# Masked copies of a key half, one behind each of four exponentials instead of four in one block

**Profile.** How to read it: one execution, slowest core, us unless ns; L and a number is a source line. 1 busy time by engine, 2 the same in 40 slices (tenths; PEclk the granted TensorE clock), 3 DMA queues, 4 the chain that set the end, 5 groups by cost and what they waited for, 6 DMA issues and landing times.

```text
span 1306.2 us, 26191 instructions
## 1 busy us (share of the span) xinstructions
PE 1073.2 (82%) x6722; PEld 765.3 (59%) x6748; DVE 702.7 (54%) x1607; ACT 787.8 (60%) x1838; POOL 493.2 (38%) x915
## 2 busy tenths in 40 slices
PE   3568889999988999998898999999636836999990
PEld 3535455555555555555544788888514635888880
DVE  7776556666666666666663443334398931111114
ACT  3437677777777777777764455555465603555563
POOL 4068762222333222233232133333323773333343
PEclk9889999999999999999998999999857977999995
DMA  9911100000000000000014111111260112211116
GB/s 206 176 38 40 34 24 2 1 0 0 0 0 0 0 0 0 0 0 0 1 65 137 38 46 43 44 45 41 83 203 17 52 47 58 54 49 49 49 34 193
DMA packets 70862, 61.04 MB, mean 47 GB/s; under 512 B 7980, under 2 KB 61264, under 8 KB 70803
## 3 DMA queue, kind: packets, MB, share of 16 engines
q1 hardware_dynamic: 61494, 43.06, 13.7%
q0 software_dynamic: 8640, 16.93, 4.0%
q10 hardware_dynamic: 672, 0.36, 0.1%
HBM read 31.83 MB, written 29.41 MB: 47 GB/s over the span
## 4 chain that ended last, share of the span: by engine, by line
PE 64%; DVE 9%; POOL 7%; issue 7%; ACT 5%; SPq 4%; DMA 3%; ACTq 0%; POOLq 0%; DVEq 0%
PE psum L1322 11%; PE psum L1225 10%; PE psum L1341 9%; PE psum L1282 8%; POOL sorted_rows L1467 6%; PE psum L1211 5%; PE psum L1133 5%; DVE mpart L729 4%; PE psum L1135 4%; PE psum L1134 4%; PE psum L1305 3%; ACT kz L1008 2%; SPq L434 2%; PE psum L1285 2%; ACT pT L1040 2%
## 5 line engine op out<-in xcount | busy, mean ns | idle before, releaser
L729 DVE TENSOR_REDUCE mpart<-psum 128x4 f32<-128x512 f32 x576 | 358.2, 683 | 207.9 <-PE psum L1285 117.3
L1040 ACT ACTIVATE pT<-psum 128x512 f32<-128x512 f32 (+3 forms) x768 | 336.3, 502 | 150.1 <-PE psum L1341 142.5
L1341 PE MATMUL psum<-qm,kz 128*128 128x512 f32 (+2 forms) x768 | 293.9, 409 | 46.9 <-ACT pT L1040 44.3
L1544 POOL TENSOR_SCALAR_AFFINE_SELECT pT<-pT 128x128 f32<-128x128 f32 x512 | 149.9, 304 | 370.3 <-ACT pT L1040 366.1
L1491 POOL DMA_INDIRECT expert_rows<-yo,destf x142 | 137.8, 970 | 281.9 <-ACT yo L939 170.4
L1282 PE MATMUL psum<-kz,qs 128*128 128x512 f32 x576 | 230.8, 416 | 11.6 <-ACT qs L1011 9.0
L1341 PEld LDWEIGHTS psum<-qm,kz 128*128 128x128 f32 x768 | 142.5, 191 | 113.1 <-ACT pT L1040 85.0
L634 DVE TENSOR_TENSOR gl<-psum,gh 128x128 fp32r<-128x128 f32 x142 | 41.4, 291 | 229.2 <-ACT gh L914 229.2
L1322 PE MATMUL psum<-pT,Vs 128*32 128x512 f32 (+3 forms) x1536 | 151.6, 510 | 7.2 <-POOL pT L1544 7.2
L1467 POOL DMA_INDIRECT sorted_rows<-rows,slot_i x128 | 129.7, 1013 | 71.3 <-issue 36.2
L1282 PEld LDWEIGHTS psum<-kz,qs 128*128 128x128 f32 x576 | 108.2, 190 | 69.2 <-DVE mpart L729 31.5
(11 more groups left out here) (213 smaller groups left out, 1656.4 us busy)
## 6 DMA issues: line engine op xcount, KB each, us to landing
sorted_rows<-pad_rows SPq DMA_DIRECT2D x2, 4615.0 KB, 40.0
xg<-sorted_rows SPq DMA_DIRECT2D x142, 65.0 KB, 1.8
yback<-expert_rows SPq DMA_DIRECT2D x16, 512.0 KB, 7.4
wst<-in_W SPq DMA_DIRECT2D x4, 1024.0 KB, 6.0
expert_rows<-yo,destf POOLq DMA_INDIRECT x142, 2.2
xres<-in_x SPq DMA_DIRECT2D x4, 512.0 KB, 8.7
sorted_rows<-rows,slot_i POOLq DMA_INDIRECT x128, 2.3
vraw<-in_w SPq DMA_DIRECT2D x1, 2048.0 KB, 11.8
```

What stands on the lines that cost most here:

```text
L729: nc.vector.reduce_max(mpart[:, :, i, jt], psum[:, bank, :].rearrange("p (j k) -> p j k", j=HPG), AX).then_inc(sem("ring_vec"), 1)
L1040: nc.scalar.activation(pT[:, (g % 4) * HPG + j, 0:width], psum[:, bank, skip:skip + width], ACT.Exp, scale=HD ** -0.5).then_inc(sem("exp_d ...
L1341: nc.tensor.matmul(psum[:, 4 + (NB * n + u) % SCORES, 0:width + skip], kz[n % 2][:, j, jt * P:(jt + 1) * P], qm[n % 2][:, q0 - skip:q0 + w ...
L1544: nc.gpsimd.affine_select(out=blk, in_=blk, compare_op=ALU.is_ge, fill=0.0, base=0, pattern=[[1, P]], channel_multiplier=-1).then_inc(sem( ...
```

**Timings so far.**

- median of 3 runs: 1318.77 us (1314.87 to 1319.3)
- the profiled execution: 1307.92 us, its span 1306.2 us
- busy of the span: PE 1073.2 us (82%), DVE 702.7 (54%), ACT 787.8 (60%), POOL 493.2 (38%)
- exponentials, line 1040: x768, 336.3 us busy; ACT idle before them 150.1 us
- score products, line 1341: x768, 293.9 us busy; PE idle before them 46.9 us
- masked key copies, line 1008: x128, 77.7 us busy, from 68.8 to 645.9 us
- from 300 to 600 us of the span: PE waited 22.3 us, 23 times, for exponentials before score products; ACT waited 65.3 us, 62 times, for score products before exponentials

**Task.**

```python
q = split_heads(lora_linear(x, wq, aq, bq))
k = split_heads(lora_linear(x, wk, ak, bk))
v = split_heads(lora_linear(x, wv, av, bv))
scores = jnp.einsum('bhqd,bhkd->bhqk', q, k) / jnp.sqrt(jnp.float32(HEAD_DIM))
causal = jnp.tril(jnp.ones((S, S), dtype=bool))
scores = jnp.where(causal, scores, -jnp.inf)
attn = jax.nn.softmax(scores, axis=-1)
ctx = jnp.einsum('bhqk,bhkd->bhqd', attn, v)
```

**Modification.** The four masked copies of a key half no longer stand together. ScalarE makes the first behind one exponential and the other three behind the next three exponentials; the ring's bank is handed back after the fourth copy, as before. The two key units move two steps ahead in the list, from step 6 to 4 and from step 34 to 32, on every engine. Before the first turn (n < 0 in part) the copies of the front stay in one block, and in turn -1 there are no exponentials between them.

```diff
@@ ring_units
-                if u == 6 and nxt:
+                if u == 4 and nxt:
                     units.append((u, ("k", 1)))
...
-                if u == 34 and nxt2:
+                if u == 32 and nxt2:
                     units.append((u, ("k", 0)))
@@ stack_unit
+                    def head(j):
+                        return nc.scalar.activation(kz[m % 2][:, j, r], psum[:, bank, :], ACT.Copy,
+                                                    scale=cst[:, C_HEAD + j:C_HEAD + j + 1])
+                    if n >= -1:
+                        head(0)
+                        return head
                     for j in range(HPG):
-                        last = nc.scalar.activation(kz[m % 2][:, j, r], psum[:, bank, :], ACT.Copy,
-                                                    scale=cst[:, C_HEAD + j:C_HEAD + j + 1])
+                        last = head(j)
...
                 last.then_inc(sem("ring_sca"), 1)
+                return None
@@ body of ScalarE
+                    if opened is not None:
+                        head, j = opened
+                        last = head(j)
+                        opened = (head, j + 1) if j + 1 < HPG else None
+                        if opened is None:
+                            last.then_inc(sem("ring_sca"), 1)
                     for w, bank, idx in mine.get(u, ()):
-                        stack_unit(n, turn, w, bank, idx)
+                        assert opened is None
+                        head = stack_unit(n, turn, w, bank, idx)
+                        opened = (head, 1) if head is not None else None
```

More of the change, by code:

```diff
@@ L1025, in body @@
                 cn = Count(n, turn)
-                mine = {}
+                mine, opened = {}, None
                 for u, w in ring_units(n):
```

**Effect.** The kernel now needs 1.4% more time.

The changed kernel took 1337.78 us (median of 4 runs, 1334.62 to 1339.41) against 1319.03 us before: a ratio of 1.0145, 95% interval 1.0116 to 1.0175, some 19 us slower. The profiled execution has a span of 1337.6 us. The two profiled executions lie further apart than the medians, 31.5 us by their spans, as the one of the kernel before took 1307.92 us. ScalarE does the same 128 masked copies and 768 exponentials; the new thing on the page is TensorE's wait ahead of the ring products (line 1296, before 1282): 47.6 us, where it had been 11.6 us.

What follows compares the result with a forecast made beforehand. No engine was taken as full: ScalarE, TensorE and VectorE hold each other up through three score banks and a four-bank ring. About +0.4 us a turn over 15 turns, +6 us on 1319.03, gave 1325 us, range 1307 to 1337.

Steps and rivals of the forecast that it cites:

- the sum of the turn's waits: Attention turn: key half 1 at most +9 us in 15 turns, half 0 -0.3 to +0.4 us a turn, together about +6 us.
- TensorE's stall of 2.2 us behind the block of half 1: Key half 1: looks like a gain of 33 us in 15 turns, but ScalarE runs through it with unchanged work.
- The held bank stops TensorE at step 9: Key half 1: TensorE stops at step 9 instead of 10, restarts after the last copy, one more product to do, 0.22 us.
- At half 1 the transposes come straight behind score 4: Key half 1: transposes (0.60 us) directly follow score 4, its exponential takes 0.49 us, the first copy waits about 0.4 us.
- Half 0, -0.3 to +0.4 us a turn: Key half 0: block of 2.42 us hardly costs under the value products; interleaving holds its bank, frees some waits: -0.3 to +0.4 us.
- the next score comes behind that: Key half 0: interleaved from step 32, the bank is held over four products and the next score follows; no separate size.
- a gain from fewer waits of ScalarE: Key half 0: interleaving frees some of ScalarE's waits for VectorE-paced products; no separate size.
- The two halves together: Key halves 1 and 0 in the attention turn: about +0.4 us a turn, times 15, +6 us.
- The other side: Both halves: TensorE keeps ahead, ScalarE's 0.64 us wait and as much at half 0 vanish, 15 us less; faster by over 0.3%: 0.26.

**Why the forecast had the direction right, and the size wrong.**

The forecast was 1325 us, and it took 1337.78 us. Two steps of it failed: the sum of the turn's waits, +0.4 us, which measured 0.75 us, with key half 0 the worst of it (-0.3 to +0.4 us forecast, 0.55 us measured); and TensorE's clock, which stood nowhere in the sum and cost about as much again.

The main cause of the slower time is the ring's bank. Spread over four exponentials, the masked copies keep the key's PSUM bank until the fourth copy, past the point at which TensorE wants it for its fourth unit after the key; TensorE works in order, so that unit holds up the scores and transposes behind it. Held in this way with the copies still in one block, the kernel took 1333.60 us, 1.0164 of the kernel before, with 38.65 us for a turn in which the clock did not fall (an undisturbed turn; 37.88 us before); the changed kernel has 1.0145 and 38.63 us. With the copies spread over two exponentials, so that the bank comes back in time, it took 0.9982 and 37.66 us. Holding the bank does the harm, spreading the copies does none.

- **TensorE's stall of 2.2 us behind the block of half 1 looks like the gain, but ScalarE works through it: right.** TensorE's 2.21 us behind the block stood beside a ScalarE without a gap. The kernels that hand the bank back in time, with both blocks two steps earlier or in two pairs, gain 0.1 to 0.2 us a turn and nothing that the time shows (ratios 1.0000 and 0.9982), not the 33 us that 15 such stalls add up to. With the blocks moved the stall was 1.4 to 1.5 us, and the time did not follow.
- **The held bank stops TensorE at step 9, until the last copy of half 1 ends: right.** The product that takes the bank starts at 395.55, behind a copy that begins at 394.76 and takes 0.74 us, after 1.64 us of idle time.
- **At half 1 the transposes come straight behind score 4, and the first copy waits 0.4 us for them: wrong.** In the turns looked at ScalarE waited 0 to 0.18 us there, and with both blocks moved to the new places the turn was 0.1 to 0.2 us shorter, not longer. Moved and spread alone, half 1 lengthened the turn by 0.22 us, not 0.6 us.
- **Half 0, -0.3 to +0.4 us a turn: too low.** With half 0 alone moved and spread, the turn was 0.55 us longer and the time 1.0099 of the kernel before. The value products do not cover it: they end before the last copy, and then a product, a score, a masked product and the query transposes have to follow before ScalarE gets its next two inputs, waits of 0.84 and 0.33 us. The forecast named this queue ("the next score comes behind that") but set against it a gain from fewer waits of ScalarE that did not come.
- **The two halves together, +0.4 us a turn, +6 us: mis-sized.** It was 0.75 us a turn, some 11 us in 15 turns. The errors on the two halves partly cancelled, 0.4 us too much on half 1 and, from the middle of its range, 0.5 us too little on half 0. So the direction came in part by luck: most of the forecast loss was put on half 1, where little of it was, and hardly any on half 0, where most of it was.
- **The clock of TensorE: missing from the sum, the other step that failed.** Behind the stall of half 1 the granted clock fell from 1.00 to 0.51, that is from 2.4 to 1.2 GHz, for 3.4 us, in 10 of 14 turns against 3 before; seven more falls at 1.65 us are 11.5 us, as much as the longer turns. In the 2.6 us ahead of one fall TensorE had been busy for 0.73 us. With six repeated products put into the stall of the changed kernel one fall was left, and the time went from 1.0145 to 1.0071 of the kernel before at the same undisturbed turn. The profile of the kernel before has three of these falls behind its own stall at half 1, and the forecast did not look at the clock along the turns.
- **The other side, that TensorE keeps ahead and the time is 15 us less: did not come.** It counted on the end of a 0.64 us wait of ScalarE for a score at half 1. That wait is still there (at 397.22 us), and at half 0 a wait of 0.84 us for a score was added.

With the longer turns sized right and nothing else the sum would have been 1319 + 11 = 1330 us. The 8 us that are then missing can be laid to the falls of the clock, which cost 11.5 us more in the profiled executions; how many the kernel before had in the executions behind its 1319 us is not known.

**What to carry to other kernels.**

A buffer's cost is the time from fill to release, counted in units of the ring that it belongs to. Before a reader's work is spread out, count how many units the producer makes until the bank comes round, and end the reading before that: here two pairs cost nothing, four single copies 1.5%. And when a wait is moved or split on TensorE, read the granted clock along the stretches behind it, before and after: a stall may be paid a second time in the work that follows.

**What the runs showed of the hardware.**

- The clock fell for 3.4 us each time in the turns of attention, and in the changed kernel all ten falls came at the end of TensorE's stall at half 1 or within 1.4 us of it. In one of them a value-product pair took 2.30 us instead of 1.71 us. Behind a stall of the same 2.2 us, that of half 1's block, it fell in 3 of 14 turns in the kernel before and in 8 of 14 when only half 0 was changed, whose copies begin some 17 us ahead of that block (363.97 against 381.42 us). So the stall's own length does not say how often it falls. Over the kernels with no products added in the stall, the falls went with the undisturbed turn: 3 at 37.7 and 37.9 us, 5 at 38.1, 8 at 38.4, 8 and 10 at 38.6 us. What ties the two together stays open. Each count is from one profile, but the granted clock of the whole execution goes the same way in every run: 0.928 to 0.930 in the four of the changed kernel, 0.932 to 0.943 in 40 of the kernel before.
- Filling the stall with products that compute the same thing again took the falls from 10 to 1 in the changed kernel and from 8 to 0 in the one with half 0 alone changed, and the time down by 0.7% and 0.9% of the kernel before. The Trainium skill, page "TensorE: Matmul & The Clock Gate", section "HAM oscillation — how this bites in real kernels", tells of a kernel whose tiles each start cold after a wait; here it is one short wait per turn, and only in some turns.
- The undisturbed turns of one kernel repeat within some 0.1 us, where whole executions of one kernel spread by 2.5 to 9.3 us. The difference of 0.2 us a turn between one half's change and none could be read only there.
